# One block for the expert tiles and their combining, and an earlier place for the quantised weights of the second attention

## The diff under test

`combine` is no longer a block of its own. Its four programs become methods of a class `Combine` and are called at the end of the programs of `run_tiles`; SP, which had no program in `run_tiles`, waits for the semaphores of all scatters before its first load. In layer 0, between its last tile and its first addition, DVE quantises the weights of the second attention, with PE transposing them into the PSUM banks of the tiles and ACT copying them out. The results live on in `keep.qwT`, `keep.swb` and `keep.gbo`. The gating of the second half of `swb` stands on DVE behind its last addition.

```diff
 attention1
-            nc.vector.tensor_reduce(wmax[:], w[:], AX.X, ALU.max, ...)      # and the rest of the weights' quantising
-            ...
-            nc.vector.tensor_scalar(qw[:], w[:], -127.0, None, ALU.max).then_inc(qw_ready, 1)
...
-            for i in range(2):
-                act.wait_ge(qw_T, i + 1)
-                for k in range(KT):
-                    last = nc.scalar.activation(qwT[:, i, k, :], psE[i][:, k, :].bitcast(BF16), ACT.Copy)
-                last.then_inc(qwT_ready, 1)
-            act.wait_ge(sw_spread, 1)
-            nc.scalar.activation(swb[:].rearrange("p i d -> p (i d)"), psX[:], ACT.Copy).then_inc(swb_ready, 1)
...
-            nc.vector.tensor_scalar(swb[:, 1, :], swb[:, 1, :], keep.gate[:, 1:2], None, ALU.mult)
-            nc.vector.tensor_scalar(gbo[:], bob[:], keep.gate[:, 1:2], None, ALU.mult).then_inc(swb_gated, 1)
-            dve.wait_ge(swb_gated, 1)
 experts
-        run_tiles(nc, keep, cfg)
-        combine(nc, keep, cfg, out)
+        run_tiles(nc, keep, cfg, out)
 run_tiles
-        psG = [m.psum(f"psG{i}", [P, 2 * F]) for i in range(U)]
+        banks = [m.psum(f"psG{i}", [P, 512]) for i in range(U)]
+        psG = [bank[:, 0:2 * F] for bank in banks]
+        joined = Combine(nc, m, keep, cfg, out)
+        @block.sync
+        def _(sp):
+            for i in range(XB):
+                sp.wait_ge(y_stored[i], NT // XB * 16)
+            joined.load_and_store(sp)
 pool
-            scattered(NT - 2)
-            scattered(NT - 1)
+            joined.add_last(pool)
 act
+            if not cfg.biased:
+                for i in range(2):
+                    act.wait_ge(qw_T, i + 1)
+                    nc.scalar.activation(keep.qwT[:, i], banks[i][:, 0:D].bitcast(BF16)..., ACT.Copy)
+                act.wait_ge(sw_spread, 2)
+                for i in range(2):
+                    last = nc.scalar.activation(keep.swb[:, i, :], banks[2 + i][:, 0:D], ACT.Copy)
+                last.then_inc(swb_ready, 1)
+            act.wait_ge(share_step, 3)
+            joined.scale_last(act)
 dve
+            if not cfg.biased:
+                nc.vector.tensor_reduce(wmax[:], w[:], AX.X, ALU.max, ...)      # the same quantising
+                ...
+                nc.vector.tensor_scalar(qw[:], w[:], -127.0, None, ALU.max).then_inc(qw_ready, 1)
+                nc.vector.tensor_scalar(keep.gbo[:], keep.bob[:], keep.gate[:, 1:2], None, ALU.mult)
+            dve.wait_ge(share_step, 3)
+            joined.add_scaled(dve)
+            if not cfg.biased:
+                dve.wait_ge(swb_ready, 1)
+                nc.vector.tensor_scalar(keep.swb[:, 1, :], keep.swb[:, 1, :], keep.gate[:, 1:2], None, ALU.mult)\
+                    .then_inc(swb_gated, 1)
+                dve.wait_ge(swb_gated, 1)
 pe
+            if not cfg.biased:
+                pe.wait_ge(qw_ready, 1)
+                ...                                                          # 8 transposes, 4 matmuls, as before
-def combine(nc, keep, cfg, out):
-    ...
+class Combine:
+    ...                                                                      # the same four programs
```

More of the change, by code:

```diff
@@ L796, in attention1 @@
         amax, sx, rsx = (m.sb(n, [P, NB]) for n in ("amax", "sx", "rsx"))
[L797 to L803, removed]
+        qwT, swb, gbo = keep.qwT, keep.swb, keep.gbo
+        wkT, wvT, bqb, bvb, bk = keep.wkT, keep.wvT, keep.bqb, keep.bvb, keep.bk
         headmask = m.sb("headmask", [P, 8])
@@ L824, in attention1 @@
         y1, y2 = m.sb("y1", [P, 2, D]), m.sb("y2", [P, D])
-        gbo = m.sb("gbo", [P, D])
         psS = [m.psum(f"psS{i}", [P, 4, P]) for i in range(2)]
@@ L842, in attention1 @@
         ctx_loaded, mask_loaded = ([m.sem(f"{n}{u}") for u in range(U)] for n in ("ctx_loaded", "mask_loaded"))
-        w_step, qw_ready, diag_ready, qw_T, sw_spread, qwT_ready, swb_ready, swb_gated = m.sems(
-            "w_step qw_ready diag_ready qw_T sw_spread qwT_ready swb_ready swb_gated")
         x_step, qx_ready, padded, padded2 = m.sems("x_step qx_ready padded padded2")
@@ L1051, in _ @@
             quantise_x(0)
-            dve.wait_ge(swb_ready, 1)
-            nc.vector.tensor_scalar(swb[:, 1, :], swb[:, 1, :], keep.gate[:, 1:2], None, ALU.mult)
-            nc.vector.tensor_scalar(gbo[:], bob[:], keep.gate[:, 1:2], None, ALU.mult).then_inc(swb_gated, 1)
-            dve.wait_ge(swb_gated, 1)
             dve.wait_ge(padded, 3)
@@ L1175, in _ @@
                 pe.sem_inc(s, free)
[L1177 to L1190, removed]
             pe.wait_ge(qx_ready, 1)
@@ L1604, in _, with run_tiles @@
             dve.wait_ge(done, 1)
-def run_tiles(nc, keep, cfg):
+def run_tiles(nc, keep, cfg, out):
     F, K, NT, KT, HT, HP = cfg.width, cfg.top, cfg.tiles, D // P, cfg.hidden_tiles, cfg.hidden_rows
@@ L1637, in run_tiles @@
             "h_T hT_ready down_done y_ready y_free g_biased share_step w_copied")
+        joined = Combine(nc, m, keep, cfg, out)
+        if not cfg.biased:
+            w = keep.w
+            wmax, ws, wrs = (m.sb(n, [P, 2, KT]) for n in ("wmax", "ws", "wrs"))
+            qw = m.sb("qw", [P, 2, KT, D], BF16)
+            diag = m.sb("diag", [P, 2, KT, P])
+            w_step, qw_ready, diag_ready, qw_T, sw_spread, swb_ready, swb_gated = m.sems(
+                "w_step qw_ready diag_ready qw_T sw_spread swb_ready swb_gated")
         block = ctx.enter_context(nc.Block())
@@ L1767, in _ @@
                 every_tile(act, step)
+            if not cfg.biased:
+                for i in range(2):
+                    act.wait_ge(qw_T, i + 1)
+                    nc.scalar.activation(keep.qwT[:, i], banks[i][:, 0:D].bitcast(BF16).rearrange("p (k d) -> p k d", k=KT), ACT.Copy)
+                act.wait_ge(sw_spread, 2)
[4 more added lines that the diff above has]
+            joined.scale_last(act)
         @block.vector
@@ L1780, in _ @@
             dve.wait_ge(share_step, 2)
-            nc.vector.tensor_reduce(cfg.share[:], is_slot[:], AX.X, ALU.add)
+            nc.vector.tensor_reduce(cfg.share[:], is_slot[:], AX.X, ALU.add).then_inc(share_step, 1)
             def hidden(b, e=None, meanwhile=None):
@@ L1847, in _ @@
                 every_tile(dve, step, mybir.EngineType.DVE)
+            if not cfg.biased:
+                nc.vector.tensor_reduce(wmax[:], w[:], AX.X, ALU.max, apply_absolute_value=True).then_inc(w_step, 1)
+                dve.wait_ge(w_step, 1)
+                nc.vector.tensor_scalar(ws[:], wmax[:], 1.0 / 127.0, QEPS, ALU.mult, ALU.max).then_inc(w_step, 1)
+                dve.wait_ge(w_step, 2)
+                nc.vector.reciprocal(wrs[:], ws[:]).then_inc(w_step, 1)
+                dve.wait_ge(w_step, 3)
+                for i in range(2):
+                    for k in range(KT):
+                        nc.vector.tensor_scalar(w[:, i, k, :], w[:, i, k, :], wrs[:, i, k:k + 1], ROUND, ALU.mult, ALU.add)
+                        last = nc.vector.tensor_scalar(diag[:, i, k, :], keep.ident[:], ws[:, i, k:k + 1], None, ALU.mult)
+                last.then_inc(diag_ready, 1)
+                dve.wait_ge(diag_ready, 1)
+                nc.vector.tensor_scalar(w[:], w[:], ROUND, 127.0, ALU.subtract, ALU.min).then_inc(w_step, 1)
+                dve.wait_ge(w_step, 4)
+                nc.vector.tensor_scalar(qw[:], w[:], -127.0, None, ALU.max).then_inc(qw_ready, 1)
[7 more added lines that the diff above has]
+                dve.wait_ge(swb_gated, 1)
         @block.tensor
@@ L1870, in project_up @@
                 for k in range(0 if cfg.biased else KT):
-                    last = nc.tensor.matmul(psG[b.u][:], xT[:, b.u % 2, k, :], cfg.wup[:, bass.ds(e, 1), k, :],
+                    last = nc.tensor.matmul(psG[b.u], xT[:, b.u % 2, k, :], cfg.wup[:, bass.ds(e, 1), k, :],
                                             start=(k == 0), stop=(k == KT - 1))
@@ new lines, in _ @@
+            if not cfg.biased:
+                pe.wait_ge(qw_ready, 1)
+                for i in range(2):
+                    dst = banks[i][:, 0:D].bitcast(BF16).rearrange("p (k d) -> p k d", k=KT)
+                    for k in range(KT):
+                        for o in range(KT):
+                            last = nc.tensor.transpose(dst[:, k, o * P:o * P + P], qw[:, i, o, k * P:k * P + P], keep.ident_bf[:])
+                    last.then_inc(qw_T, 1)
+                for i in range(2):
+                    for k in range(KT):
+                        last = nc.tensor.matmul(banks[2 + i][:, k * P:k * P + P], keep.ones[:], diag[:, i, k, :],
+                                                start=True, stop=True)
+                    last.then_inc(sw_spread, 1)
@@ new lines, with __init__, load_and_store, add_scaled @@
+class Combine:
+    G = 4
+    RB = 4
+    def __init__(self, nc, m, keep, cfg, out):
+        self.nc, self.keep, self.cfg, self.out = nc, keep, cfg, out
+        self.rows = m.sb("rows", [P, self.RB, self.G, D])
+        self.loaded = [m.sem(f"loaded{i}") for i in range(self.RB)]
```

(53 more changed lines are left out.)

## The program it belongs to

```python
x = x + tanh(g_xattn[0]) * L0_xattn(layernorm(x), ctx, ...)
x = x + tanh(g_ffn[0])   * L0_ffn(layernorm(x), ...)      # top 2 of 16 experts
x = x + tanh(g_xattn[1]) * L1_xattn(layernorm(x), ctx, ...)
x = x + tanh(g_ffn[1])   * L1_ffn(layernorm(x), ...)      # top 4 of 16 experts

def _quant_weight(w):
    s = maximum(max(abs(w), axis=1, keepdims=True) / 127.0, EPS)
    q = clip(round(w / s), -127.0, 127.0)
    return (q, s)

def _w8a8_linear(x, w, b):
    qx, sx = _dyn_quant(x)
    qw, sw = _quant_weight(w)
    return einsum('bnc,oc->bno', qx, qw) * (sx * sw[:, 0]) + b
```

## The kernel as it stood

| what | value |
|---|---|
| median of 3 runs | 1131.38 us (1130.9 to 1132.33) |
| the profiled execution, its own time | 1128.2 us |
| the profiled execution, its span | 1126.5 us |
| mean granted PE clock | 0.846 |
| PE busy | 801.7 us (71%) |
| DVE busy | 779.0 us (69%) |
| ACT busy | 559.5 us (50%) |
| POOL busy | 509.1 us (45%) |

### Its profile

One profiled execution on the slowest core, in us unless ns is written; L12 is line 12 of the kernel. 1 busy time (PEld: TensorE's weight loads), 2 busy tenths in 40 slices (PEclk: granted clock), 3 DMA queues, 4 the chain that ended last, 5 costly groups with the idle time before them and its releaser, 6 DMA issues. The chain is left out here.

```text
span 1126.5 us, 22030 instructions
## 1 busy us (share of the span) xinstructions
PE 801.7 (71%) x6146; PEld 541.8 (48%) x6147; DVE 779.0 (69%) x2011; ACT 559.5 (50%) x1472; POOL 509.1 (45%) x590
## 2 busy tenths in 40 slices
PE   2588888888772866601668888857239999999930
PEld 1223333332271655400335555536128999999930
DVE  7888878886357222228768888834987888888748
ACT  2046666667522433314268888842125566565612
POOL 5624434440013777733314445312144666667634
PEclk9569999999955999955779999965559999999975
DMA  7846665662061333341000000003912222222339
GB/s 236 182 100 125 135 133 125 127 132 40 2 229 32 95 102 102 103 144 62 7 15 15 22 14 14 0 1 118 431 73 68 89 91 90 88 84 93 84 105 305
DMA packets 107017, 113.06 MB, mean 100 GB/s; under 512 B 10705, under 2 KB 97633, under 8 KB 106209
## 3 DMA queue, kind: packets, MB, share of 16 engines
q1 hardware_dynamic: 91056, 76.46, 24.6%
q0 software_dynamic: 12288, 33.57, 9.8%
q10 hardware_dynamic: 3616, 2.36, 0.9%
HBM read 76.12 MB, written 36.24 MB: 100 GB/s over the span
## 5 line engine op out<-in xcount | busy, mean ns | idle before, releaser
L547 DVE TENSOR_REDUCE a_nm<-a_psA 128x2 f32<-128x512 f32 x256 | 167.9, 687 | 39.8 <-PE a_psA L645 37.1
L491 ACT ACTIVATE a_E<-a_psB 128x512 f32<-128x512 f32 x256 | 145.9, 597 | 89.4 <-PE a_psB L680 66.2
L1868 PE MATMUL L_t_psG<-L_t_xT,L_t_wtile 128*128 128x128 f32 x1280 | 159.2, 278 | 2.0 <-ACT L_t_xT L1696 1.9
L1868 PEld LDWEIGHTS L_t_psG<-L_t_xT,L_t_wtile 128*128 128x128 f32 x1280 | 153.6, 193 | 14.0 <-issue 9.9
L1666 POOL DMA_INDIRECT L_results<-L_t_y,L_target x128 | 127.5, 996 | 72.0 <-DVE L_t_y L1823 53.2
L1660 POOL DMA_INDIRECT L_t_x<-L_normed,L_source x128 | 124.4, 972 | 58.5 <-PE L_t_psX L1856 31.1
L680 PE MATMUL a_psB<-a_qstk,a_kstk 60*128 60x256 bf16 x512 | 97.2, 282 | 29.9 <-DMA a_kstk<-a_stack 11.3
L899 POOL TENSOR_TENSOR a_kexp<-a_kT,a_headmask 128x1024 f32<-128x1024 f32 x32 | 60.0, 1897 | 110.6 <-DVE a_kT L1073 84.9
L645 PE MATMUL a_psA<-a_kstk,a_qstk 60*128 60x256 bf16 x512 | 105.3, 300 | 5.9 <-DVE a_nm L547 3.3
L965 ACT ACTIVATE a_E<-a_S,a_nmax 128x128 f32<-128x128 f32 x256 | 98.8, 389 | 2.4 <-DVE a_rden L1102 2.4
L1723 ACT ACTIVATE L_t_wtile<-L_wup 128x1024 f32 x80 | 83.5, 1046 | 23.0 <-issue 13.9
(11 more groups left out here) (243 smaller groups left out, 1693.8 us busy)
## 6 DMA issues: line engine op xcount, KB each, us to landing
L_c_rows<-L_results SPq DMA_DIRECT2D x24, 512.0 KB, 4.7
a_stack<-a_hi SPq DMA_DIRECT2D x32, 192.0 KB, 2.4
a_qstk<-a_stack SPq DMA_DIRECT2D x32, 192.0 KB
a_kstk<-a_stack SPq DMA_DIRECT2D x32, 192.0 KB
a_stack<-a_mid SPq DMA_DIRECT2D x32, 128.0 KB, 2.1
L_normed<-L_r_xn SPq DMA_DIRECT2D x2, 2048.0 KB, 8.3
L_wdown<-in_L_down SPq DMA_DIRECT2D x1, 4096.0 KB, 35.0
L_wup<-in_L_up SPq DMA_DIRECT2D x1, 3072.0 KB, 15.9
```

The lines of the kernel that those rows point to most:

```text
L491: nc.scalar.activation(E[:, c % 8], psB[c % 2][:], ACT.Exp, scale=SCALE0).then_inc(b_exp, 1)
L547: nc.vector.tensor_reduce(nm[:, v, tt, 4 * k + e:4 * k + e + 3:2], psA[c % 2][:], AX.X, ALU.max, negate=True).then_inc(a_max, 1)
L1868: last = nc.tensor.matmul(psG[b.u][:, f * P:f * P + P], wtile[:, b.u % 2, k, f * P:f * P + P], xT[:, b.u % 2, k, :], start=(k == 0), stop= ...
```

## Expected

No engine's work was taken to bound the changed stretch, but a chain of stages: 7.8 + 4.3 + 5.0 + 0.3 - 0.5 = 16.9 us, shaded to 16, so 1131.4 - 16 = 1115.4 us, range 1111 to 1122.

## Timing with the edit

Change in run time: -0.96%.

| what | before | changed |
|---|---|---|
| median of 4 runs | 1131.29 us (1130.9 to 1132.33) | 1119.44 us (1117.97 to 1121.28) |
| ratio to before | | 0.9904, 95% interval 0.9892 to 0.9916 |
| the profiled execution, its own time | 1128.2 us | 1119.77 us |
| its span | 1126.5 us | 1118.0 us |
| mean granted PE clock | 0.846 | 0.845 |

The change takes 11.85 us off the median. The two profiled executions are only 8.5 us apart, because the one of before was 3 us faster than its median. About 2.3 us of this stands in the first attention, which is the same code in both kernels.

What follows compares the result with a forecast made beforehand.

Steps and rivals of the forecast that it cites:

- The exit of the tiles: Between the last scatter's landing and the first load of results, waiting falls by 7.8 us in layer 0, 4.3 in layer 1.
- The joint behind the additions, 1.8 us, stays: Between layer 0's additions and the second attention, the engines' common wait keeps its length of 1.8 us.
- this way back: Part of the tiles' long exit may be POOL's work after indirect DMAs, reappearing behind the additions; gain shaded from 16.9 to 16 us.
- The three gains that the prediction counted: Waiting before the first loads falls 7.8 us in layer 0, 4.3 in layer 1; moving the weights' work gains 5.0 plus 0.3.
- The prediction's strongest way to a slower kernel: All 7.8 and 4.3 us move to later joints; quantising and memory layout slow last scatters and tiles by 6 us: 1132.7 us.
- The weights: Second attention's start: DVE's quantising, 5.0 us on the path, is hidden after layer 0's tiles; ACT's copies give at most 0.3.
- The gating of the scales behind the additions: Behind the last addition, gating `swb` adds one small DVE operation with its wait to the path, about 0.5 us.
- The new memory layout: In the slower case, it slows the tiles, and DVE's quantising the last scatters, by 6 us together.

## Afterwards

### Why the prediction was right in sign and range and too large by a third

The forecast was 1115.4 us, 16 us less than before; it came out at 1119.44 us, 11.85 us less, inside the range of 1111 to 1122.

**The main cause of the measured outcome** has two gains and one loss. The quantising of the weights left the start of the second attention: 5.66 us less from VectorE's first work there to ScalarE's first copy of transposed inputs. With the weights moved and tiles and combining left as two blocks, the kernel took 1124.08 us, 6.2 us less than before. And the loads of the results no longer wait for the joint behind the tiles, the point that all engines pass together at the end of a block: 8.07 us less in layer 0 and 4.74 us in layer 1 between the last scatter and the first load. But in layer 0, 7.24 us came back behind the additions, 6.84 us of them at the next joint, because GpSimd's flush of 7.9 us moved there. With the blocks merged and the weights left where they were, the kernel took 1125.44 us, only 4.8 us less than before.

**The exit of the tiles.** The prediction took 7.8 us in layer 0 and 4.3 us in layer 1 for the waiting between the last scatter's landing and the first load. Both gaps went, and slightly more than forecast, 8.07 and 4.74 us.

**The step that failed** is "The joint behind the additions, 1.8 us, stays". The prediction kept the joint between layer 0's additions and the second attention at its old length; in the changed kernel it took 8.62 us. Most of the long exit of the tiles was not the price of a joint; it was GpSimd's own flush (DRAIN) at the end of its block, 7.91 us in layer 0 and 4.47 us in layer 1, after a stretch of indirect DMAs that it had issued. With the joint behind the tiles gone, the flush came at the next joint, 7.90 us behind the additions of layer 0, where the second attention waits for it. The prediction named this way back and gave it 0.9 us; it was worth 6.8 us. With one more flush put behind the last scatter of each layer, while the results are loaded, the one at the joint fell to 0.04 us and the joint from 8.62 to 1.82 us, and the kernel took 1111.24 us, 7.15 us less than the changed kernel when each is held against before.

**What was luck.** The three gains that the prediction counted came 1.1 us above its figures in all, which covered part of the miss. And the prediction gave no reason why layer 1's flush should cost nothing behind its additions. Had the part of it that lies under the last stores stood on the path, the time would have been about 1123.4 us (an estimate: 1119.44 us and the 3.9 us of it that lie ahead of the stores' end), outside the range. The prediction's strongest way to a slower kernel adds up to 1132.6 us by its own terms, not 1132.7.

**Layer 1 gave almost nothing back.** There the flush of 4.47 us stands at the end of the program. It starts at 1113.35, runs beside the last stores, which SyncE waits for until 1117.29, and ends 0.5 us behind them at 1117.82; the span ends at 1118.0. With the flush put behind the last scatter, the stretch from there to the end stayed at 38.1 us.

**The weights.** The prediction had 5.0 us plus at most 0.3 us for them, hidden in their new place, and the runs agree: 5.66 us. The gating of the scales behind the additions was put at 0.5 us and took 0.4. The weights' work ends on ScalarE at 491.44, 2.1 us before the first rows of results arrive at 493.5. With the weights moved alone, and the joint in its old place, it ended 6.0 us ahead of the end of GpSimd's flush. The last two scatters, which now have VectorE's work beside them, took 1.08 us each and not 0.97, which is 0.2 us in all; that the work is the cause was not tried by itself. The new memory layout cost the tiles next to nothing: from GpSimd's flush behind the lists of rows to the last scatter, layer 0 took 129.9 us before and 130.1 after, and layer 1 253.5 and 253.8.

**What the profile could have told.** A gap of 8.3 us at one joint and 1.8 us at another, with the same engines, is hardly "the joint" both times. An engine that arrives late is the first thing to look for, and what most plainly set the first joint apart was the run of indirect DMAs on GpSimd ahead of it. The trace of the kernel before holds the answer among its sequencers' instructions: GpSimd's flush from 486.94 to 494.85, right ahead of the first load at 495.08. The Trainium skill, DMA: Bandwidth & Descriptors, section SWDGE vs HWDGE vs iDMA, says that for DMAs issued from GpSimd, software on its own cores computes the descriptors and appends them to rings. This agrees with the page of the profile, which lists 33.57 MB in a queue of kind software_dynamic, and it makes GpSimd the engine to look at; the 7.9 us are this trace's.

### What to carry to other kernels

Taking a joint away takes its waiting away only where no engine brings work of its own to it; else the work waits at the next joint. Before such a change is counted, look in the trace for the engine that arrives last and for what its sequencer does there. After a series of indirect DMAs from GpSimd, try a flush where GpSimd would be idle: here one instruction was worth 7 us out of 1119, and it also delayed GpSimd's first additions, by which 0.8 us of it was lost.

### What the runs showed of the hardware

**The flush grows with the indirect DMAs that GpSimd issued since its last flush.** Counted from the start of the flush, or from the end of GpSimd's last DMA where the flush was dispatched ahead of it:

| indirect DMAs since the last flush | flush, us | us for each |
|---|---|---|
| 40 | 3.32 | 0.083 |
| 56 | 4.65 | 0.083 |
| 72 | 5.93 | 0.082 |
| 88 | 7.26 | 0.083 |
| 96 | 7.90 to 7.91 | 0.082 |
| 160 | 4.47 to 4.49 | 0.028 |

It does not depend on how long ago they landed: in the changed kernel the flush came 17 us after the last landing (about 489.0 us) and took 7.90 us, against 7.91 us right behind it. With no indirect DMA since the last flush it takes about 0.04 us, or as long as an addition that GpSimd still has under way: 1.09 and 1.99 us behind the lists of rows, where it ended 0.07 us after such an addition. The Trainium skill, VectorE: DVE Perf Modes, section The DRAIN you can't avoid, tells of DRAINs of about 12 ns, constant, on all five engines, which come from a program's preamble and postamble. The DRAINs here stand at the ends of the kernel's blocks, and their length varies: many take 0.01 us on PE, ACT, DVE and SP, and GpSimd's took up to 7.91.

**The last row of the table stays open.** 160 DMAs should take 13.2 us at the rate of the others. In each of the five traces with no flush half way, GpSimd pauses behind its 113th indirect DMA of layer 1: the next one starts 3.36 to 3.37 us later, with no engine to wait for. In the changed kernel:

```profile
1003.95 0.97 POOL L1624 DMA_INDIRECT L_t_x<-L_normed,L_source  x1 [0.39 <-PE L_t_psX L1855]
1007.32 0.99 POOL L1630 DMA_INDIRECT L_results<-L_t_y,L_target  x1 [2.40 <-issue]
1008.61 0.97 POOL L1624 DMA_INDIRECT L_t_x<-L_normed,L_source  x1 [0.30 <-issue]
```

With a flush after 88 of them this pause is not there. So GpSimd may well do part of the flush's work by itself at some count. That is argued and not shown: what the count is, and what is done there, was not tried.
